# Four-layer image network on one core: the squared norm of the attention scan moves to ScalarE, its denominator is formed from the length's reciprocal, and the last stage asks for its rows earlier

### What does this kernel compute?

```
def step(prev, inp):
    mn, bst, mx = inp
    prev_n = prev / (jnp.linalg.norm(prev, axis=-1, keepdims=True) + EPS)
    d_ad = jnp.maximum(jnp.sum(mn * prev_n, axis=-1), 0.0)
    cur = (d_ad[:, None] * prev + mx[:, None] * bst) / (d_ad + mx + EPS)[:, None]
    return (cur, cur)
_, gen = jax.lax.scan(step, jnp.zeros((b, c), x.dtype), xs)
out = feats.at[:, :, mask_point_idx].set(gen.transpose(1, 2, 0))
```

### Which lines change?

In the scan:

- sq leaves VectorE. ScalarE forms it behind each root, by an Identity activation with the same scale and bias, and h waits for it.
- den is formed as wp x inv + (similarity + epsilon). It needs nothing of its own step, and stands behind t. The memset of the first denominator goes.
- r stands ahead of w, and rho ahead of the switch.

In the last stage SyncE asks for the rows of images 0 and 1 at the start, and for those of image b + 2 behind the features of image b, ahead of its x.

```diff
--- before.py
+++ after.py
@@ -2251,6 +2251,8 @@
                     act.wait_ge(s_h, s + 1)
                     nc.scalar.activation(sm[:, (s + 1) % 2, 7:8], sm[:, s % 2, 0:1], ACT.Sqrt, bias=gq[:, T % 2, s % P:s % P + 1],
                                          scale=tt[:, s:s + 1]).then_inc(s_root, 1)
+                    nc.scalar.activation(sm[:, (s + 1) % 2, 1:2], sm[:, s % 2, 0:1], ACT.Identity, bias=gq[:, T % 2, s % P:s % P + 1],
+                                         scale=tt[:, s:s + 1]).then_inc(s_sq, 1)
                     if k == 5 and n:
                         carry(n - 1)
                     if k == 6 and n:
@@ -2277,8 +2279,7 @@
                 nc.vector.memset(pz[:, :, :].rearrange("p s b -> p (s b)"), 0.0).then_inc(s_init, 1)
                 nc.vector.memset(d1[:, 0, :, 0:1], 0.0).then_inc(s_init, 1)
                 nc.vector.memset(sm[:, :, :].rearrange("p a c -> p (a c)"), 0.0).then_inc(s_init, 1)
-                nc.vector.memset(g[:, :, :, :, 0:1].rearrange("p a k q c -> p (a k) (q c)"), 0.0)
-                nc.vector.memset(dd[:, 0:1], 1.0).then_inc(s_init, 1)
+                nc.vector.memset(g[:, :, :, :, 0:1].rearrange("p a k q c -> p (a k) (q c)"), 0.0).then_inc(s_init, 1)
                 dve.wait_ge(s_const, 32)
                 e8 = idn[0:B, 0:B]
                 nc.vector.tensor_copy(sel[:, :, :], bass.AP(e8.tensor, e8.offset, list(e8.ap) + [[0, P]])).then_inc(s_sel, 1)
@@ -2332,20 +2333,20 @@
                         squares(T)
                     dve.wait_ge(s_inv, s + 1)
                     nc.vector.scalar_tensor_tensor(t, inv[i], 0.0, p_[i], ALU.max, ALU.mult).then_inc(s_t, 1)
+                    nc.vector.scalar_tensor_tensor(den, wp[i], inv[i], mxe[:, s:s + 1], ALU.mult, ALU.add).then_inc(s_den, 1)
+                    if s:
+                        dve.wait_ge(s_sq, s)
                     dve.wait_ge(s_t, s + 1)
                     nc.vector.scalar_tensor_tensor(h[i], sq[i], t, w[:, now, 1, 1 + k:2 + k], ALU.mult, ALU.add).then_inc(s_h, 1)
-                    nc.vector.scalar_tensor_tensor(den, dd[:, s:s + 1], t, mxe[:, s:s + 1], ALU.mult, ALU.add).then_inc(s_den, 1)
+                    dve.wait_ge(s_den, s + 1)
+                    nc.vector.reciprocal(r, den).then_inc(s_r, 1)
                     nc.vector.scalar_tensor_tensor(w[:, then, :, 0:c], w[:, now, :, 0:c], t, g[:, T % 2, s % P, :, 0:c],
                                                    ALU.mult, ALU.add).then_inc(s_w, 1)
-                    dve.wait_ge(s_h, s + 1)
-                    nc.vector.scalar_tensor_tensor(sq[o], h[i], t, gq[:, T % 2, s % P:s % P + 1], ALU.mult, ALU.add).then_inc(s_sq, 1)
-                    dve.wait_ge(s_den, s + 1)
-                    nc.vector.reciprocal(r, den).then_inc(s_r, 1)
                     if s + 1 < NMASK:
+                        dve.wait_ge(s_r, s + 1)
+                        nc.vector.scalar_tensor_tensor(rho[o], r, -1.0, r, ALU.mult, ALU.max).then_inc(s_rho, 1)
                         if k == K - 1:
                             switch(n, then, (s + n + 2) % 3)
-                        dve.wait_ge(s_r, s + 1)
-                        nc.vector.scalar_tensor_tensor(rho[o], r, -1.0, r, ALU.mult, ALU.max).then_inc(s_rho, 1)
                         wn = w[:, then, 0, 2 + k:3 + k] if k < K - 1 else w[:, (s + n + 2) % 3, 0, 1:2]
                         dve.wait_ge(s_w, s + 1)
                         nc.vector.tensor_scalar(wp[o], wn, r, 0.0, ALU.mult, ALU.max).then_inc(s_wp, 1)
@@ -2387,14 +2388,18 @@
             def _(sp):
                 sp.dma_start(idn[:, :], eye).then_inc(s_const, 16)
                 sp.dma_start(idx0[:, :], mask_idx.rearrange("(t p) -> p t", p=P), allow_slow_non_contiguous=True).then_inc(s_const, 16)
+                def rows(b):
+                    sp.dma_start(g[:, b % 2, :, :], gen[b].rearrange("(t p) h -> p t h", p=P)).then_inc(s_g[b % 2], 16)
+
+                rows(0)
+                rows(1)
                 for b in range(B):
-                    if b >= 2:
-                        sp.wait_ge(s_sc, 16 * TM * (b - 1))
-                    sp.dma_start(g[:, b % 2, :, :], gen[b].rearrange("(t p) h -> p t h", p=P)).then_inc(s_g[b % 2], 16)
                     sp.wait_ge(s_sc, 16 * TM * (b + 1))
                     if b >= 2:
                         sp.wait_ge(s_t, (b - 1) * HT)
                     sp.dma_start(f[:, b % 2, :, :], ft[b].rearrange("(t p) h -> p t h", p=P)).then_inc(s_f[b % 2], 16)
+                    if b + 2 < B:
+                        rows(b + 2)
                     for q in range(2):
                         if b:
                             sp.wait_ge(s_o, ((b - 1) * 2 + q + 1) * (HT // 2))
```

### What does the profiler show before the change?

The page is one execution under the profiler, slowest core; times in us unless marked ns, Lnnn a source line. Parts: engine busy times, 40 slices in busy tenths (PEclk is TensorE's granted clock), DMA queues, the critical chain, the costliest instruction groups (busy, mean ns, idle before and its releaser), DMA issues. The chain is left out here.

```text
span 14685.3 us, 297339 instructions
## 1 busy us (share of the span) xinstructions
PE 10796.8 (74%) x113226; PEld 7857.0 (54%) x113226; DVE 8873.9 (60%) x20267; ACT 6706.6 (46%) x10775; POOL 5138.0 (35%) x3844
## 2 busy tenths in 40 slices
PE   8655665999999999787787879986774677454432
PEld 3243222777777777666666668852322333344432
DVE  3213444777777777788888843322544545599992
ACT  5311222777777777566666632245233444222220
POOL 0002443656555655433333345520000689200001
PEclk9878887999999999999999989998787888555555
DMA  6686775111111111111111159997899666300008
GB/s 261 186 183 187 241 234 188 40 40 43 40 43 40 43 40 41 47 46 70 47 54 62 47 209 363 363 327 257 315 377 384 234 200 221 86 25 23 18 10 324
DMA packets 1298491, 2188.40 MB, mean 149 GB/s; under 512 B 116749, under 2 KB 951069, under 8 KB 1231781
## 3 DMA queue, kind: packets, MB, share of 16 engines
q1 hardware_dynamic: 878084, 1649.47, 33.9%
q10 hardware_dynamic: 398624, 463.54, 8.9%
q0 software_dynamic: 20608, 58.22, 1.4%
HBM read 1371.45 MB, written 799.58 MB: 148 GB/s over the span
## 5 line engine op out<-in xcount | busy, mean ns | idle before, releaser
L781 POOL TENSOR_TENSOR la_s<-la_s,la_mx 128x512 f32<-128x512 f32 x2048 | 2093.2, 1043 | 1458.0 <-DVE la_mx L740 1457.6
L820 ACT ACTIVATE la_et<-la_pt 128x512 f32<-128x512 f32 x2048 | 1120.2, 598 | 723.4 <-PE la_pt L652 723.4
L652 PE MATMUL la_pt<-la_idn,la_s 128*128 128x128 f32 x8192 | 1174.4, 289 | 214.8 <-POOL la_s L781 214.3
L740 DVE TENSOR_REDUCE la_mx<-la_s 128x16 f32<-128x1024 f32 x1024 | 1243.0, 1214 | 17.7
L732 DVE TENSOR_TENSOR la_s<-la_ps,la_post 128x2048 f32<-128x2048 f32 x512 | 1167.5, 2280 | 25.1 <-PE la_ps L638 25.1
L652 PEld LDWEIGHTS la_pt<-la_idn,la_s 128*128 128x128 f32 x8192 | 921.6, 146 | 328.1 <-issue 224.2
L2252 ACT ACTIVATE cs_sm<-cs_sm,cs_gq,cs_tt 8x1 f32<-8x1 f32 x1024 | 395.0, 386 | 1187.6 <-DVE cs_sm L2336 1187.6
L2135 PE MATMUL cs_tb<-cs_tt,cs_sel 8*128 8x16 f32 x2048 | 448.2, 370 | 652.6 <-DVE cs_tt L2334 652.6
L1439 PE MATMUL pj_pp<-pj_pw,pj_at 128*128 128x256 f32 x4096 | 927.5, 380 | 0.0
L956 PE MATMUL gm_xp<-gm_fws,gm_y 128*128 128x258 f32 x2048 | 561.6, 421 | 421.7 <-ACT gm_ri L1040 421.7
L1439 PEld LDWEIGHTS pj_pp<-pj_pw,pj_at 128*128 128x128 f32 x4096 | 759.3, 190 | 92.9
(11 more groups left out here) (327 smaller groups left out, 27151.3 us busy)
## 6 DMA issues: line engine op xcount, KB each, us to landing
f_xt<-in_x SPq DMA_DIRECT2D x128, 1024.0 KB, 7.9
i_xr<-in_x SPq DMA_DIRECT2D x64, 2048.0 KB, 9.0
x<-pj_o SPq DMA_DIRECT2D x64, 2048.0 KB, 10.2
f_xt<-x SPq DMA_DIRECT2D x128, 1024.0 KB, 13.7
i_xr<-x SPq DMA_DIRECT2D x64, 2048.0 KB, 14.5
x<-i_xo ACTq DMA_DIRECT2D x64, 2048.0 KB, 14.6
sp_xt<-x SPq DMA_DIRECT2D x144, 512.0 KB, 4.6
out<-sp_xt SPq DMA_DIRECT2D x144, 512.0 KB, 2.9
```

The source lines that it names most:

```text
L652: last = nc.tensor.transpose(t_bank(S, i)[:, h, :], s[:, S % RS, i, h, :], idn[:, :])
L740: nc.vector.reduce_max(mx[:, S % RS, ts, :].rearrange("p t h -> p (t h)"), s[:, S % RS, ts].rearrange("p t h (d i) -> p (t h d) i", d=2), ...
L781: nc.gpsimd.tensor_tensor(sv, sv, mb, ALU.subtract).then_inc(s_sub, 1)
L820: nc.scalar.activation(et[:, k % RT].rearrange("p h n -> p (h n)"), t_bank(S, i)[:, :, :].rearrange("p h n -> p (h n)"), ACT.Exp).then_inc ...
```

### How long did it take before?

| | us |
|---|---|
| median of three runs | 14682.73 |
| the profiled execution | 14687.5 |
| its span on the core | 14685.3 |
| TensorE busy | 10796.8 (74%) |
| VectorE busy | 8873.9 (60%) |
| ScalarE busy | 6706.6 (46%) |
| GpSimd busy | 5138.0 (35%) |

### What was expected?

VectorE's step chain was taken to bound the scan, transfers the last stage. Scan 217 (243.5 less 26) plus last stage 17 made 234, from 14687.5 to 14453.5; the median 4.8 lower gave 14449, range 14394 to 14520.

### Did it help?

Run time went down by 1.2%.

| | us |
|---|---|
| before, median | 14684.2 |
| changed, median of four runs | 14509.68 (14501.75 to 14518.68) |
| ratio | 0.988 (0.9868 to 0.9893) |
| the profiled execution | 14501.75, span 14500.0 |

The change saves 174.5 us.

What follows compares the result with a forecast made beforehand.

Steps and rivals of the forecast that it cites:

- What bounds the scan: Scan: a VectorE stage, 373.76 of 400 us busy, 1,024 steps of 1.57 us with eleven instructions each.
- The forecast's own signs: Scan: a step over 1.33 us, or no wait for the broadcast, would make the forecast wrong.
- So h starts at 0.21: Scan step on VectorE: h starts 0.21 us after t, behind den, which has a scalar operand.
- back to VectorE 0.04: Scan step: len can start 0.04 us after ScalarE's root ends, making the root the last wait by 0.02.
- The rival of the dearer loop: Scan: the loop through ScalarE costs 0.10 us more each step, 69 in all, 14518; chance 0.12.
- The wait for the broadcast: Scan blocks: VectorE waits 0.52 us for TensorE before the scan instruction, some 33 us over the 63.
- for the grams: Scan blocks with gram products: ScalarE waits before its evictions, some 45 us; 1.09 in each of 24 blocks, 26 lost.
- The last stage: Bound by transfers; earlier row requests fill the hole in DMA: 17 us gained, ends nothing and 25.
- The order rival: Scan: VectorE's order gives nothing, only the removed instruction counts, 138 us; with the last stage 14528; chance 0.05.
- The slower rival: Scan: Identity isn't in the root's activation table; two table loads a step, 2,097 us slower, 16,780; chance 0.02.
- TensorE's clock: Scan's gram blocks: TensorE gets its upper clock, the 1.09 goes, 26 us more gained, 14423; chance 0.12.

Runs made afterwards that it cites:

- the run with both exchanges: The changed kernel with h waiting first for t, then the squared norm, and len first for the root, then rho: 14430.58 us, ratio to before 0.9824.

### Why was the forecast right in its direction, and 61 us off?

- **What bounds the scan** was right: VectorE's chain of one step. That the squared norm leaves, that den and r go ahead, and that r's latency is then hidden are each confirmed, alone (130 and 194 us) and in the timeline.
- **The forecast's own signs** said that a step over 1.33, or no wait for the broadcast, would make it wrong. Both came, 1.41 and 0.4 us. So the step's length was wrong, though the time is within the range.
- **"So h starts at 0.21"** and **"back to VectorE 0.04"** are the two terms that failed. Each took a hand-over from a row with one wait. The change puts a second wait ahead of h, and makes the root the last signal at len, where two waits already stood; in both the last signal is in the separate instruction. That is 0.05 and 0.06 a step, measured as 42 and 45 us of the scan when each is mended alone. With both mended the step is 1.28, the forecast's 1.29, and the scan gains 231 us where 217 were forecast; as the change was written it gained 147.
- **The rival of the dearer loop** had the size and the place for the second half (0.10 a step, 14518), but its reason, the second activation behind the root, was wrong: the second activation is still there in the run with both exchanges, and len starts 0.03 behind the root. That rival is also why the range reached to 14520; without it the upper end was 14487, below the result. So that the range held is in part luck. It was the forecast's list of what the change adds that was one short: it counted instructions and signals, and not waits for an instruction.
- **The wait for the broadcast** (33) was right for a step of 1.29; that **for the grams** was too high (26, with 18.2 measured at len). At 1.41 neither came (0.4 and 1.5), and that hid part of the error: 1,023 steps at 0.125 are 128, less these 59 is 69, and the scan is 70 off its forecast.
- **The last stage** was mis-sized: 17 forecast, 28.6 measured by the length of the stage. The hole in the earlier trace rows was costed by its deepest 3 us, 2.1. Windows of 3 us over the whole stage show what it was: their shortfall from 396 GB/s adds up to 48 us before and 22 after. 3 of the 26 less are at the start, as forecast (2.7), and 23 in the seven holes, 3.3 each with their flanks. The ends of the range, 0 and 25, missed it too; the whole stage now runs at a mean share of 1.00 instead of 0.94.
- The order rival (only the count of instructions matters) is refuted: the order alone, with the same eleven instructions, gives 194 us. The Trainium skill, page "VectorE: DVE Perf Modes", section "The DRAIN you can't avoid", says that the next instruction can't issue until the pipe is empty, but also that one which isn't held starts earlier; the prediction took the rule without this exception. The trace agrees with the exception: such rows overlap by 0.07. The section's finding that a semaphore costs nothing extra, measured there on eight copies, doesn't carry over: here the place of one wait is worth 85 us. The slower rival fell as well: the Identity ran in 0.37 behind each root with no table load.
- TensorE's clock stayed near its lower level, 0.52 on the mean of the window above. By windows of a block's length 12 of 64 show more than 0.50 (0.54 to 0.65), 7 of 63 did before: that rival's condition came in a few blocks only.

What stays open: why a separate wait takes the 0.07. The trace doesn't show such instructions, so whether it is their own issue or that of the one behind was not measured.

### What carries over to other kernels?

Where two waits stand ahead of an instruction on a latency-bound chain, look in the built program which of them has an instruction of its own, and let that be the signal that is there early. In a forecast, count waits per instruction as well as instructions: a result moved to another engine brings a wait with it, and here two late waits cost 84 us, where the move without them was worth 36. And when a chain gets shorter, work out again when each helper's inputs arrive: helpers moved by a step or two were worth 52 us more.

### What did the runs show of the hardware?

- A VectorE instruction whose last signal is in a wait of its own starts 0.26 us after a t of 0.15; with the signal in the instruction it is 0.18 to 0.19. From ScalarE to VectorE it is 0.10 and 0.03 after the activation's end. In the one run that has it, a satisfied wait in the separate place added 3 us over 1,023 steps.
- SyncE's queue can be held long by one small request. In the changed last stage the 1 MB of rows takes SyncE 31.9 us to issue, while the engines stay busy with what was asked for before (a share of 0.97 or more in every window of 3 us meanwhile), and x is asked for only then. It cost nothing here, since the engines never ran empty; with the rows asked for behind x the stage is as long (310.4 against 311.1):

```profile
14222.75 0.71 SPq L2400 DMA_DIRECT2D fp_f<-ft  x1
14223.50 31.91 SPq L2392 DMA_DIRECT2D fp_g<-gen  x1
...
14255.46 3.96 SPq L2407 DMA_DIRECT2D fp_x<-x  x2
```
